# Two chained non-local attention layers on eight cores: dummy matmuls that read a built-in constant, and a later difference of the first maxima

### What does this kernel compute?

```python
# layer 0: embedded-Gaussian non-local block, CI = 64
phi    = einsum('dc,bcn->bdn', w_phi, xf) + b_phi
theta  = einsum('dc,bcn->bnd', w_theta, xf) + b_theta
g      = einsum('dc,bcn->bnd', w_g, xf) + b_g
attn   = softmax(einsum('bnd,bdm->bnm', theta, phi), axis=-1)
y      = einsum('bnm,bmd->bnd', attn, g)
x1     = einsum('cd,bnd->bcn', w_mask, y) + b_mask + xf

# layer 1: q and k are conv_block(x1), Ck = 16
conv_block(x) = w2 @ relu(w1 @ x + b1) + b2
S      = softmax(einsum('bcn,bcm->bnm', q, k), axis=-1)
out    = x1 + einsum('bcm,bnm->bcn', x1, S)
```

### Which lines change?

The tile `warm`, its memset on VectorE and its semaphore go. The dummy matmuls and the small exponential that loads ScalarE's table read `nc.const_aps.tensor(0.0, [P, P])` instead, one column of zeros that GpSimd writes ahead of the kernel's first barrier, read as 128 columns with step 0. VectorE's subtraction `own` (the second maximum minus the first) moves from ahead of the four low parts to behind them, and with it ScalarE's exponential `factor` of the first quarter moves from `place_negmax` to behind the third exponential. Three waits go: ScalarE's and VectorE's on `first_loaded`, and ScalarE's on `nat_ready` in `place_negmax`.

```diff
-        warm = sb("warm", [P, P])
+        zeros = nc.const_aps.tensor(0.0, [P, P])
...
-            pe.wait_ge(warm_ready, 1)
             for _ in range(WARM_UP):
-                mm(nat[0][:, 0:P], warm[:, :], warm[:, :], start=True, stop=True)
+                mm(nat[0][:, 0:P], zeros, zeros, start=True, stop=True)
             pe.wait_ge(first_loaded, 16)
             projection(0)
...
             def place_negmax(t, h):
                 act.wait_ge(negmax_spread, SPREAD.index((t, h)) + 1)
                 operand, columns, r = max_row(t, h)
-                if (t, h) == (0, 1):
-
-                    act.wait_ge(nat_ready, FIRST_UNITS + 2)
                 copy(operand[r:r + 1, columns], spread_bank(t, h)[r:r + 1, :QUART]).then_inc(negmax_placed[t, h], 1)
-                if h == 1:
-
-                    of = HALVED.index(t)
-                    if t == 0:
-                        act.wait_ge(own_ready, 1)
-                    less = own[:, of, :] if t == 0 else negmax[:, t, 1, :].bitcast(f32)
-                    run(factor[:, of, :], less, ACT.Exp).then_inc(factor_ready, 1)
+                if h == 1 and t > 0:
+                    factors(t)
+
+            def factors(t):
+
+                of = HALVED.index(t)
+                if t == 0:
+                    act.wait_ge(own_ready, 1)
+                less = own[:, of, :] if t == 0 else negmax[:, t, 1, :].bitcast(f32)
+                run(factor[:, of, :], less, ACT.Exp).then_inc(factor_ready, 1)
...
-            act.wait_ge(warm_ready, 1)
-            run(probs[0, 0][:, 0, 0:1], warm[:, 0:1], ACT.Exp)
-            act.wait_ge(first_loaded, 16)
+            run(probs[0, 0][:, 0, 0:1], zeros[:, 0:1], ACT.Exp)
+
             theta_high(0)
...
                 if (name, *of) == ("exp", 0, 2):
+                    factors(0)
                     act.wait_ge(late_loaded, 16)
...
                 dve.wait_ge(part_max_ready, FIRST_UNITS + 2)
                 vec.tensor_reduce(negmax[:, 0, 1, :], first_max[:, :, :].bitcast(f32), AX.X, ALU.min).then_inc(negmax_ready, 1)
+
+            def own_first():
+
                 dve.wait_ge(negmax_ready, 1)
                 vec.tensor_tensor(own[:, 0, :], negmax[:, 0, 1, :].bitcast(f32), first_max[:, :, 0].bitcast(f32),
                                   ALU.subtract).then_inc(own_ready, 1)
...
-            vec.memset(warm[:, :], 0.0).then_inc(warm_ready, 1)
             vec.memset(w_value[CI:, :], 0.0).then_inc(value_zeroed, 1)
-            dve.wait_ge(first_loaded, 16)
             phi_with_one(0)
...
                     theta_low(1)
                     phi_low(2)
                     theta_low(2)
+                    own_first()
```

More of the change, by code:

```diff
@@ L198, in attention_program @@
         late_loaded = sem("late_loaded")
-        warm_ready = sem("warm_ready")
         value_zeroed = sem("value_zeroed")
```

### What does the profiler show before the change?

How to read it: one execution, slowest core, us unless ns; L and a number is a source line. 1 busy time by engine, 2 the same in 40 slices (tenths; PEclk the granted TensorE clock), 3 DMA queues, 4 the chain that set the end, 5 groups by cost and what they waited for, 6 DMA issues and landing times.

```text
span 68.8 us, 1382 instructions; the slowest of 8 cores (68.0 to 68.8 us)
## 1 busy us (share of the span) xinstructions
PE 64.8 (94%) x476; PEld 60.7 (88%) x476; DVE 43.6 (63%) x104; ACT 39.0 (57%) x85; POOL 8.0 (12%) x18
## 2 busy tenths in 40 slices
PE   3999999999999999999999999999999999999940
PEld 3989797879899999999998999899889999999930
DVE  2005699997989407991279666912898869957050
ACT  3507577374433585845974759758738656636300
POOL 6704253950000000000000000000000000000000
PEclk9999999999999999999999999999999999999998
DMA  0751810000000000000000000000000000022202
GB/s 0 204 178 29 328 65 0 0 0 10 0 0 0 0 0 0 0 0 10 5 0 5 0 0 0 0 10 0 0 0 0 0 0 10 0 82 70 76 1 75
DMA packets 1812, 1.99 MB, mean 29 GB/s; under 512 B 205, under 2 KB 1678, under 8 KB 1806
## 3 DMA queue, kind: packets, MB, share of 16 engines
q1 hardware_dynamic: 1662, 1.84, 8.3%
q10 hardware_dynamic: 144, 0.07, 0.4%
HBM read 1.38 MB, written 0.52 MB: 28 GB/s over the span
## 4 chain that ended last, share of the span: by engine, by line
PE 89%; DVE 6%; issue 1%
PE acc L447 39%; PE nat L383 10%; PE st L418 6%; PE st L422 6%; PE st L420 5%; PE nat L487 5%; PE post L466 3%; PE acc L335 3%; PE post L394 2%; PE nat L394 2%; DVE first_max L644 2%; PE post L447 2%; PE post L458 2%; PE post L354 1%; DVE phi_one L619 1%; DVE res L712 1%
## 5 line engine op out<-in xcount | busy, mean ns | idle before, releaser
L542 ACT ACTIVATE probs<-st 128x512 f32<-128x512 f32 x32 | 19.1, 598 | 13.7 <-PE st L420 8.8
L644 DVE TENSOR_REDUCE part_max<-nat 128x1 f32<-128x512 f32 x28 | 18.4, 686 | 2.3 <-PE nat L383 1.8
L447 PE MATMUL acc<-g_val,probs 128*128 128x129 f32 x128 | 17.1, 276 | 0.1
L447 PEld LDWEIGHTS acc<-g_val,probs 128*128 128x128 f32 x128 | 16.1, 191 | 0.8 <-issue 0.3
L447 PE MATMUL acc<-v_val,probs 128*128 128x129 f32 x112 | 15.2, 275 | 0.0
L447 PEld LDWEIGHTS acc<-v_val,probs 128*128 128x128 f32 x112 | 13.9, 191 | 0.2
L418 PE MATMUL st<-theta,phi 128*128 128x256 f32 x32 | 9.1, 305 | 0.0
L420 PE MATMUL st<-theta_max,phi_one 65*128 65x256 f32 x30 | 7.9, 283 | 0.0
L422 PE MATMUL st<-q,k 128*128 128x256 f32 x32 | 7.1, 303 | 0.0
L383 PE MATMUL nat<-k,q 128*128 128x512 f32 x16 | 6.4, 445 | 0.0
L418 PEld LDWEIGHTS st<-theta,phi 128*128 128x128 f32 x32 | 6.1, 190 | 0.3 <-issue 0.2
(11 more groups left out here) (92 smaller groups left out, 86.6 us busy)
## 6 DMA issues: line engine op xcount, KB each, us to landing
x_sb<-x_dram SPq DMA_DIRECT2D x4, 128.0 KB, 3.0
xt<-x_turned_dram SPq DMA_DIRECT2D x1, 512.0 KB, 3.3
out_dram<-res SPq DMA_DIRECT2D x3, 128.0 KB, 1.8
w_late<-late_dram SPq DMA_DIRECT2D x1, 192.0 KB, 3.4
out_dram<-res SPq DMA_DIRECT2D x2, 64.0 KB, 1.7
w_first<-w_dram ACTq DMA_DIRECT2D x1, 68.0 KB, 3.0
w_value<-value_dram SPq DMA_DIRECT2D x1, 65.0 KB
```

What stands on the lines that cost most here:

```text
L447: last = mm(sums_of(n, c), probs[t, u][:, i, chunk(c)], value[:, 2 * u + i, :], start=clears, stop=u == units[-1] and i == 1, skip_group_c ...
L542: run(probs[t, u][:, :, :], st[n % 2][:, :].rearrange("p (m n) -> p m n", m=2), ACT.Exp).then_inc(probs_ready, 1)
L644: vec.reduce_max(to, nat[NAT_RING["nat", n]][:, :], AX.X, negate=negate).then_inc(part_max_ready, 1)
```

### What were the times without the change?

| quantity | before |
|---|---|
| time, median of 3 (lowest to highest) | 70.52 us (70.51 to 70.7) |
| the profiled execution's own time | 70.59 us |
| its span, slowest core (all cores) | 68.8 us (68.0 to 68.8) |
| mean granted TensorE clock, cores | 0.997 to 1.000 |
| TensorE matmul / weight load busy | 64.8 us (94%) / 60.7 us (88%) |
| VectorE / ScalarE / GpSimd busy | 43.6 (63%) / 39.0 (57%) / 8.0 us (12%) |
| chain that ended last, by engine | TensorE 89%, VectorE 6%, issue 1% |
| costliest lines of that chain | L447 39%, L383 10%, L418 6%, L422 6%, L420 5%, L487 5% |
| x loads, four of 128 KB | 3.0 us from issue to landing (median) |

### What did the forecast say?

From about 11.6 us to the last evictions, TensorE alone was taken to bound the kernel, so an earlier start moves the end. 0.25 - 0.03 + 0.02 gave some 0.24 us of 70.52: likeliest 70.28 us, range 70.05 to 70.60.

### What happened to the run time?

The kernel now needs 0.73% less time.

The kernel with the change takes 70.15 us (median of 6 executions) against 70.53 us before. The ratio is 0.9927 with a 95% interval of 0.9906 to 0.9949, so the change makes it faster by 0.73%, about 0.51 us. Two of the six executions, of 71.76 and 71.97 us, were disturbed ones; the ratio leaves them out, the median doesn't, so the two medians differ by 0.38 us only. The time lies inside the range of the prediction, but the gain is over twice the forecast one (0.51 against 0.24 us).

A forecast was written before the change was run, and what follows sets the result against it.

The forecast's parts named there:

- moving the subtraction: VectorE at 11.60 us, ahead of the low parts: TensorE's next scores would hardly start sooner, about 0.02 us won.
- The dummies' start: First 4.4 us: without the memset TensorE begins its dummy matmuls near 0.80, not 1.06; 0.25 us gained at the projection.
- the work pulled into TensorE's slower time: Projection of 6.58 us: if TensorE's rise stays put, work ahead of it runs slowly; up to 0.1 us lost, 0.03 counted.
- the landing of the first weights: Ahead of the projection: weights issued at 0.74 land at 3.74 us, so the loads allow almost all of the 0.25 us.
- The waits: The omitted waits on ScalarE and VectorE, which others had met already, were held to be worth nothing.
- The feared side: Dummies end before loads land, TensorE's rise comes later, work from 6.6 to 8.6 us slows: about 70.9 us; slower 0.09.

### Why the forecast gain was half of the measured one

The main cause of what was measured, and of the miss, is that VectorE's work behind the first maxima was on the path: TensorE's next scores waited for the low parts (phi and theta less their rounded high parts) that VectorE makes there, and the subtraction held these up. The prediction counted 0.02 us for moving the subtraction, on the argument that TensorE works on the g values from 12.37 to 13.42 us meanwhile and would hardly start the next scores sooner. With the move alone the kernel took 0.30 us less (ratio 0.9957, 0.9940 to 0.9974), and from the second spread of the first quarter (TensorE turning the negated maxima over all units into a row) to the last matmul 54.21 us in place of 54.49, in the mean of the cores. The exponential of the factor, which was moved along, is not the reason, since 0.27 us also came with it left in place (below). That term was too small by about 0.28 us, and it is the one that made the forecast of 0.34% wrong against 0.73% measured.

**Where it was misread.** TensorE appeared busy up to the scores, and the chain of waits named only TensorE. These rows of the kernel before, timeline of core 5, lie behind the reading:

```profile
11.46 0.61 POOL L779 CAST theta<-theta_max 64x512 fp32r<-64x512 f32 x1 [1.38 <-ACT theta_max L509]
...
12.11 0.49 DVE L615 SCALAR_TENSOR_TENSOR phi<-st,w_first,phi 64x256 fp32r<-64x256 f32 x1
...
12.63 0.48 DVE L615 SCALAR_TENSOR_TENSOR theta<-st,w_first,theta_max 64x256 fp32r<-64x256 f32 x1
```

A pipelined matmul is shown for 0.27 us while the next one starts 0.12 us behind it, so the end of the last g matmul at 13.42 covered the wait. The weight loads show it. The last one for the g values began at about 13.05 (12.19 + 1.05 - 0.19), and the one for the scores could have followed 0.12 us later, at about 13.17; it came at 13.43, with 0.20 us of idle time marked ahead of it. Theta's low part ended at 13.11, and TensorE came 0.32 us behind that; with one more low part put in ahead it ended at 13.60, and TensorE came at 13.92, again 0.32 us behind. What fills these 0.32 us no run shows. With the low parts earlier the weight load followed the g values with no gap (12.77, 0.12 us behind the last g weight load). VectorE's low parts came 0.5 us sooner (0.02 us ahead of the second spread instead of 0.49 us behind it), and only 0.28 us of it could be used, since they stopped being what came last. The added low part, which delayed the others by 0.41 us, made the kernel 0.44 us slower (ratio 1.0063, 1.0048 to 1.0078), so there was no room there at all.

**What the 0.47 us were.** The prediction read them as the time that the subtraction holds VectorE, which is right, and did not ask why 128x2 elements need as long as a 64x256 operation. They were a wait for GpSimd: the subtraction (11.60 to 12.07) began while GpSimd copied theta from one tile to another (11.46 to 12.07), and ended within 0.02 us of the copy. With the copy held back until the subtraction was done, it took 0.16 us and the kernel 0.31 us less (ratio 0.9956, 0.9943 to 0.9968), though the subtraction had not been moved. The Trainium skill says as much in "SBUF — State Buffer", section "Who interferes with whom": "A DVE instruction with two SBUF inputs contends with a GpSimd instruction that reads SBUF". The traces agree, with 0.47 against 0.16 us for the same instruction. By that page an instruction with at most one SBUF input outside the two-port modes does not contend, and the low parts, which take one of their two large operands from PSUM, fit: they keep their 0.48 and 0.49 us whether GpSimd's sums or its copy run beside them. The moved subtraction still collides (13.80 to 14.28, with GpSimd's sums until 14.27), but behind the low parts it costs little.

**The dummies' start, right in size.** The prediction had 0.25 us less 0.03 for the work pulled into TensorE's slower time. With the constant alone the kernel took 0.25 us less (ratio 0.9964, 0.9951 to 0.9978). One step inside missed: it took the landing of the first weights, 3.74 us, as good for all cores. In that execution they landed between 3.67 and 4.21 us, by core, and the kernel before already had them between 3.42 and 3.88 us. TensorE's first weight load started at 0.75 on every core, but the projection's came between 3.71 and 4.25 us, and on six of eight cores TensorE waited for the landing; its mean start moved from 4.00 to 3.97 us only. The projection itself lost less by this than its weight load: the end of its second pass moved from 5.13 to 5.00 us in the mean, and the second spread of the first quarter by as much, from 11.25 to 11.13 us. Part of that can be TensorE's faster rate, which some cores had reached by then. With the change whole the end of the projection came at 4.97 us, and in the six traced executions that start from the memset between 5.08 and 5.32 us, which bears out that the projection ends sooner. That an earlier start of the dummies brings the faster rate sooner is not shown.

**The waits, not quite nothing.** The prediction held that waits met long before are worth nothing. With the three left out alone, ScalarE's and VectorE's first operations began 0.07 to 0.08 us sooner behind the same matmul (5.30 us in place of 5.37 and 5.38), and TensorE's first scores, which need their results, 0.64 to 0.65 us behind the projection in place of 0.72, on all eight cores. These two waits, on the first weights, were on the path; the third, on the row maxima, was worth nothing, as held. The time moved by about 0.07 us (ratio 0.9990, 0.9979 to 1.0001), which its interval does not quite tell from none.

**The feared side.** The hole between the dummies and the projection did open, up to 0.45 us wide, and the kernel did not lose by it. The core with the widest one ran its projection in 0.70 us, at the faster rate. One with a hole of 0.30 us ran it at the slower rate and ended it at 5.34 us, against 5.26 us on the slowest core before, so a late load can take the gain from a single core. From the end of the projection to the second spread the mean was 6.12 us before and 6.13 us with the constant alone, so a later rise to the faster level, which the prediction feared, did not show there.

The parts measured alone come to 0.30 + 0.25 + 0.07 = 0.62 us, and the whole to 0.51 us, with 0.36 to 0.66 us as its interval; they agree within what they are known to. The traces of before and after put 0.28 us behind the second spread and 0.24 us ahead of it, of which 0.17 us are there at the end of the projection and 0.08 us come behind it, as the two waits would have it.

### What carries over to other kernels?

Where TensorE seems busy up to an operation, compare the starts of its weight loads with their usual distance before calling the operand's producer off the path; here the shown ends of pipelined matmuls hid a wait of 0.27 us. When a tiny VectorE operation takes as long as a large one, look at what GpSimd is doing at that moment: either one can be shifted, and here a wait on GpSimd's side gained as much as the move. A start that depends on a load has to be read on all cores, not on the slowest one: in the kernel before the landings already lay 0.46 us apart.

### What did the runs show of the hardware that was not expected?

- A VectorE subtraction of 128x2 elements, both inputs in SBUF, took 0.16 us with GpSimd idle and 0.47 to 0.50 us when a GpSimd operation that reads SBUF was under way; it ended with that operation.
- One further wait that had long been met, ahead of the wait for a matmul, put the operation's start back: on ScalarE from 0.04 to 0.10 us behind the matmul's end, on VectorE from 0.04 to 0.12 us, on all eight cores.
- TensorE's rate rises at different times on the cores of one execution, though their dummies start together. In the kernel before, the projection's two passes began at 4.15 us and took 0.60 us on core 2, and began at 4.20 and took 1.06 us on core 5. The granted clock reads 1.00, which is the level of 2.4 GHz, from the start on, so the slow durations show only in the matmuls themselves. Windows of the kernel before, core 5; the column behind POOL's is the granted clock:

```profile
4.00:5.00 1.00, 1.00 (x4) 0.88 (x4) 0.00 (x0) 0.00 (x0) 0.00 (x0) 1.00 0.50 170
5.00:6.00 1.00, 1.00 (x5) 0.78 (x4) 0.59 (x2) 0.56 (x2) 0.03 (x1) 1.00 0.04 12
6.00:7.00 1.00, 1.00 (x5) 0.93 (x5) 0.56 (x2) 0.81 (x3) 0.75 (x2) 1.00 0.32 53
7.00:8.00 1.00, 1.00 (x7) 0.74 (x6) 0.97 (x2) 0.47 (x1) 0.00 (x0) 1.00 0.93 336
```

- The Trainium skill's "TensorE: Matmul & The Clock Gate", section "What's actually happening", has the throttled rate as the default and activity as what releases it; the first 128x128 matmuls of 0.42 us and the later ones of 0.27 us agree in direction, though the granted clock reads 1.00 beside both.
